# One more seven-product piece in the first pair, x low parts by accumulating transfers, and piece 1 carried, in a graph layer with a row norm

**Profile.** The page is one execution under the profiler, slowest core; times in us unless marked ns, Lnnn a source line. Parts: engine busy times, 40 slices in busy tenths (PEclk is TensorE's granted clock), DMA queues, the critical chain, the costliest instruction groups (busy, mean ns, idle before and its releaser), DMA issues.

```text
span 366.0 us, 4395 instructions
## 1 busy us (share of the span) xinstructions
PE 359.0 (98%) x1696; PEld 301.0 (82%) x1696; DVE 337.3 (92%) x413; ACT 221.0 (60%) x218; POOL 10.7 (3%) x16
## 2 busy tenths in 40 slices
PE   8999999999999999999999999999999999999993
PEld 6888888888898888888888888888889888888892
DVE  4799999987999999998997999999998999999886
ACT  5768468383683677456656368765476367848012
POOL 0000000000210000000101000000011000000000
PEclk9999999999999999999999999999999999999999
DMA  7999788635879978693398996964487997845002
GB/s 226 394 405 403 251 324 321 231 112 234 225 244 278 381 279 316 213 360 117 121 223 201 348 383 251 342 250 178 143 203 257 256 381 282 341 135 213 1 2 115
DMA packets 21812, 90.98 MB, mean 249 GB/s; under 512 B 2464, under 2 KB 3744, under 8 KB 13856
## 3 DMA queue, kind: packets, MB, share of 16 engines
q1 hardware_dynamic: 18912, 79.96, 58.0%
q0 software_dynamic: 1728, 6.29, 9.8%
q10 hardware_dynamic: 1152, 4.46, 3.2%
HBM read 80.22 MB, written 4.19 MB: 231 GB/s over the span
## 4 chain that ended last, share of the span: by engine, by line
PE 98%; DVE 1%; issue 0%; DVEq 0%; ACT 0%; ACTq 0%
PE banks L891 86%; PE banks L979 6%; PE banks L940 4%; PE banks L885 1%; PE banks L924 1%; PE banks L1036 0%; DVE rows_x L857 0%; DVE stats L726 0%; DVE rows_x L829 0%; DVE last_std L871 0%; DVEq L150 0%; ACT last_half_std L553 0%; DVE idle L761 0%; DVE last_moments L862 0%; DVE last_rstd L875 0%
## 5 line engine op out<-in xcount | busy, mean ns | idle before, releaser
L891 PE MATMUL banks<-adj_lo,x_hi 128*128 128x512 f32 (+1 forms) x373 | 142.6, 382 | 0.0
L891 PE MATMUL banks<-adj_hi,x_hi 128*128 128x512 f32 (+1 forms) x373 | 142.6, 382 | 0.0
L891 PE MATMUL banks<-adj_hi,x_lo 128*128 128x512 f32 (+1 forms) x370 | 141.4, 382 | 0.0
L891 PEld LDWEIGHTS banks<-adj_lo,x_hi 128*128 128x128 f32 x373 | 70.1, 188 | 13.5
L891 PEld LDWEIGHTS banks<-adj_hi,x_hi 128*128 128x128 f32 x373 | 70.1, 188 | 13.5
L891 PEld LDWEIGHTS banks<-adj_hi,x_lo 128*128 128x128 f32 x370 | 69.6, 188 | 13.6
L420 ACT ACTIVATE adj_hi<-adj_raw 128x2048 fp32r<-128x2048 f32 x33 | 62.4, 1906 | 15.0 <-PE banks L891 8.7
L431 ACT ACTIVATE adj_hi<-adj_raw 128x1024 fp32r<-128x1024 f32 x26 | 27.6, 1063 | 59.6 <-DVE adj_raw L581 59.6
L628 DVE TENSOR_TENSOR adj_lo<-adj_raw,adj_hi 128x1024 fp32r<-128x1024 f32 x52 | 61.3, 1220 | 0.5
L622 DVE TENSOR_TENSOR adj_lo<-adj_raw,adj_hi 128x2048 fp32r<-128x2048 f32 x25 | 56.9, 2287 | 2.5 <-ACT adj_hi L420 2.1
L632 DVE TENSOR_TENSOR sum_lo<-adj_sum,sum_hi 128x1536 fp32r<-128x1536 f32 x26 | 45.7, 1756 | 1.8
(11 more groups left out here) (111 smaller groups left out, 390.0 us busy)
## 6 DMA issues: line engine op xcount, KB each, us to landing
adj_raw<-adj_cols SPq DMA_DIRECT2D x59, 1024.0 KB, 5.8
rows_x<-x_pieces SPq DMA_DIRECT2D x31, 256.0 KB, 5.5
adj_lo<-adj_raw POOLq DMA_DIRECT2D x12, 512.0 KB, 5.7
z<-x_cols SPq DMA_DIRECT2D x16, 256.0 KB, 7.1
out<-rows_x ACTq DMA_DIRECT2D x3, 1024.0 KB, 4.1
adj_raw<-adj_cols SPq DMA_DIRECT2D x11, 256.0 KB, 6.2
adj_raw<-adj_cols SPq DMA_DIRECT2D x4, 512.0 KB, 9.3
out<-rows_x ACTq DMA_DIRECT2D x1, 768.0 KB, 3.3
```

The costliest lines, as they stand in the source:

```text
L891: mm = nc.tensor.matmul(ps, xp, ap, start=(first and i == 0), stop=(last and i == 2))
```

**Starting point.**

- median of 3 runs: 367.69 us (367.45 to 371.16)
- the profiled execution's own time, its span: 367.82 us, 366.0 us
- TensorE busy: 359.0 us (98%)
- VectorE busy: 337.3 us (92%)
- ScalarE busy: 221.0 us (60%)
- granted TensorE clock, mean: 0.999
- waits of TensorE matmuls, all: 1.2 us, once, at the start
- `x_lo` subtraction, VectorE: 0.69 us each, 15 times
- `adj_lo` subtraction of a whole piece, VectorE: 2.29 us each, 25 times
- raw `adj` piece, issue to landing: 5.8 us

**Computes.**

```python
support = x @ weight
y = (1.0 - t) * support + t * (adj @ support)
out = layernorm(x + y)          # over the 256 features, eps 1e-5
```

**Change tried.** Piece 12 of pair 0 becomes a seven-product piece. The low parts of x pieces 10, 12, 13, 14 and 15 are made as those of carried pieces are: ScalarE writes minus the high part, and a transfer adds the raw rows. For pieces of pair 0 with seven products, ScalarE's work on the next x piece moves between the two casts of the `adj` piece. Piece 1 of pairs 1 to 3 is carried too, and ScalarE handles it right after piece 0, ahead of `keep_p1`.

```diff
@@ -33,10 +33,12 @@
 
 SA, SB, SC = range(3)
 F4, F5, F6, F7 = range(4)
-SEVEN = ((9, 11, 14), (3, 5, 6, 8, 9, 11, 12, 14), (3, 5, 6, 8, 9, 11, 12, 14), (3, 5, 6, 8, 9, 11, 12))
-
-
-CARRIED = ((), (2, 4), (2, 4), (2, 4))
+SEVEN = ((9, 11, 12, 14), (3, 5, 6, 8, 9, 11, 12, 14), (3, 5, 6, 8, 9, 11, 12, 14), (3, 5, 6, 8, 9, 11, 12))
+
+
+CARRIED = ((), (1, 2, 4), (1, 2, 4), (1, 2, 4))
+
+X_CARRIED = (10, 12, 13, 14, 15)
 
 
 FORMED = (5, 6, 8, 9, 11, 12, 14, 3)
@@ -134,6 +136,11 @@
 
     return len([i for i in range(place % RAW, place + 1, RAW)
                 if RING[i][2] == "raw" and (RING[i][0] > 0 or RING[i][1] >= HEAD and RING[i][1] not in HALVED)])
+
+
+def x_lows(k):
+
+    return len([1 for j in range(k + 1) if j not in X_CARRIED])
 
 
 def carries(q, k):
@@ -231,6 +238,8 @@
         minus_hi_made = sem("minus_hi_made")
         carried_landed = {k: [sem(f"carried_landed{k}_{i}") for i in range(2)] for k in CARRIED[1]}
         banks_free = sem("banks_free")
+        x_minus_made = sem("x_minus_made")
+        x_carried_landed = {k: sem(f"x_carried_landed{k}") for k in X_CARRIED}
         lo_made = sem("lo_made")
         used = sem("used")
         sums_used = sem("sums_used")
@@ -302,7 +311,9 @@
 
             def load_x(k):
                 if k >= STAGE:
-                    sp.wait_ge(x_lo_made, k + 1 - STAGE)
+                    if k - STAGE in X_CARRIED:
+                        sp.wait_ge(x_carried_landed[k - STAGE], 16)
+                    sp.wait_ge(x_lo_made, x_lows(k - STAGE))
                 sp.dma_start(rows_x[:, (k % STAGE) * PIECE:(k % STAGE + 1) * PIECE, :],
                              x[k].rearrange("p (i f) -> p i f", i=PIECE)).then_inc(x_landed[k % STAGE], 16)
 
@@ -355,7 +366,9 @@
                         sp.wait_ge(sums_used, SUMS[q - 1, SPARE])
                         load_weight(w_again)
                     if q == 1 and k < 2:
-                        sp.wait_ge(x_lo_made, PIECES)
+                        sp.wait_ge(x_lo_made, x_lows(PIECES - 1))
+                        for j in X_CARRIED:
+                            sp.wait_ge(x_carried_landed[j], 16)
                         load_rows(0, 4 * k)
                         load_rows(0, 4 * k + 2)
                     if 0 < q < PAIRS - 1 and k >= ROWS_AT:
@@ -374,6 +387,11 @@
         @block.gpsimd
         def _(pool):
 
+            for i, k in enumerate(X_CARRIED):
+                pool.wait_ge(x_minus_made, i + 1)
+                pool.dma_start(x_lo[:, k * PIECE:(k + 1) * PIECE, :].bitcast(F32),
+                               rows_x[:, (k % STAGE) * PIECE:(k % STAGE + 1) * PIECE, :],
+                               accum_op=ALU.add).then_inc(x_carried_landed[k], 16)
             made = 0
             for q in range(PAIRS):
                 for k in CARRIED[q]:
@@ -427,6 +445,8 @@
                     return
                 nc.scalar.activation(adj_hi[:, s, A11:A22 + 1, :], adj_raw[:, n % RAW, A11:A22 + 1, :],
                                      ACT.Copy).then_inc(hi_made, 1)
+                if q == 0:
+                    x_high(k + 1)
                 act.wait_ge(sums_made, SUMS[q, k])
                 nc.scalar.activation(adj_hi[:, s, A21:A12 + 1, :], adj_raw[:, n % RAW, A21:A12 + 1, :],
                                      ACT.Copy).then_inc(hi_made, 1)
@@ -442,6 +462,10 @@
                     nc.scalar.activation(x_hi[:, k * PIECE:(k + 1) * PIECE, :],
                                          rows_x[:, (k % STAGE) * PIECE:(k % STAGE + 1) * PIECE, :],
                                          ACT.Copy).then_inc(x_hi_made, 1)
+                if k in X_CARRIED:
+                    nc.scalar.activation(x_lo[:, k * PIECE:(k + 1) * PIECE, :],
+                                         rows_x[:, (k % STAGE) * PIECE:(k % STAGE + 1) * PIECE, :],
+                                         ACT.Copy, scale=-1.0).then_inc(x_minus_made, 1)
 
             def f_high(k):
                 f = FORMED.index(k)
@@ -496,8 +520,10 @@
                 for k in range(PIECES):
                     if q == 0 and k < HEAD:
                         x_high(k)
-                    if q > 0 and k == Z_AT:
+                    if q > 0 and k == 0:
                         high(q, k)
+                        high(q, k + 1)
+                    elif q > 0 and k == Z_AT:
                         high(q, k + 1)
                         z_high(q - 1)
                     elif (q == 0 or k != Z_AT + 1) and (q < PAIRS - 1 or k != LAST + 1):
@@ -505,7 +531,8 @@
                     if q == PAIRS - 1 and k == LAST:
                         high(q, LAST + 1)
                     if q == 0 and HEAD - 1 <= k < PIECES - 1:
-                        x_high(k + 1)
+                        if k not in SEVEN[0]:
+                            x_high(k + 1)
                         if k + 1 in FORMED and k + 1 != LATE:
                             f_high(k + 1)
                     if q == 1 and k + 1 == LATE:
@@ -648,7 +675,7 @@
                 nc.vector.tensor_tensor(f_raw[:, f, F4, :], b21, f_raw[:, f, F6, :], ALU.add).then_inc(f_made, 1)
 
             def x_low(k):
-                if k > 0:
+                if k > 0 and k not in X_CARRIED:
                     stage = slice((k % STAGE) * PIECE, (k % STAGE + 1) * PIECE)
                     dve.wait_ge(x_hi_made, k + 1)
                     nc.vector.tensor_tensor(x_lo[:, k * PIECE:(k + 1) * PIECE, :], rows_x[:, stage, :],
@@ -994,6 +1021,8 @@
 
             def aggregate(q, k):
 
+                if q == 0 and k in X_CARRIED:
+                    pe.wait_ge(x_carried_landed[k], 16)
                 if q == 0 and k < HEAD:
                     head(k)
                     return
@@ -1003,7 +1032,7 @@
                 if q > 0 and k == 0:
                     pe.wait_ge(banks_free, q)
                 if q == 0:
-                    pe.wait_ge(x_lo_made, k + 1)
+                    pe.wait_ge(x_lo_made, x_lows(k))
                 if q == 0 and k in HALVED:
                     pe.wait_ge(lo_made, LO[q, k] - 1)
                     plain(q, k, BY_TILE[:2])
```

**Effect.** The edit cost 4.4% of the run time.

The changed kernel takes 384.85 us (384.12 to 386.77, 6 runs) against 367.64 us (6 runs): a ratio of 1.0444, 95% interval 1.0387 to 1.0501, so 17.2 us slower. The profiled execution took 384.35 us, with a span of 382.5 us against 366.0 us.

What follows compares the result with a forecast made beforehand. TensorE was taken to bound the kernel: 367.69 - 0.68 us for three matmuls fewer gives 367.0 us if nothing waits, about 367.5 to 369 us if the first border slips; predicted 367.1 us, between 366.6 and 369.2 us.

Steps and rivals of the forecast that it cites:

- The step that failed: Pairs 1 to 3: carrying piece 1 leaves TensorE's work as it was and spares VectorE three subtractions of 2.29 us.
- comes free early enough: At the borders after the first, piece 1's buffer was said to be free in time for its load; no size given.
- TensorE bounds the kernel, and three matmuls fewer give 0.68 us: First pair: TensorE carries 98% of the chain; one piece falls from 24 to 21 matmuls at 0.227 us, saving 0.68 us.
- The x low parts in time: Pair 0: five x low parts wait for transfers of about 5.7 us, but were ready 5 to 8 us ahead.
- The copy of the joint bank comes late at the first border: Border of pairs 0 and 1: 1.46 us to spare; fits if piece 1 lands by 81 us, else about 367.5 to 369 us.
- The strongest slower case, 374.3 us: Piece 1 lands late at all three borders, TensorE waiting up to 2.4 us at each; slower by over 1% got 5%.

**Why the prediction was wrong.**

The prediction was 367.1 us, 366.6 to 369.2 us, and 93% for within 1%; the kernel took 384.85 us, 4.4% slower.

**The main cause.** Carrying piece 1, that is making its low part by a copy and a transfer, takes a second place in the ring of five raw buffers, right where pieces 2 and 4 of the same pair already take two each. The raw load of piece 3 then waits until piece 0 of its own pair is used, about one piece later than before: at the border of pairs 1 and 2 it starts at 187.37 us, takes 8.89 us, and VectorE stands idle for 7.73 us, until 196.28 us. Piece 3 and the carried piece 4 come late one after the other, and TensorE waits. That place alone, added to the kernel before with no cast and no transfer, took 390.6 us against 367.7 us. The same place at piece 10 took 367.7 us, no change. With pieces 1 and 4 carried in place of 1, 2 and 4, the changed kernel went from 384.9 to 374.8 us.

**The step that failed.** The prediction said that carrying piece 1 leaves TensorE's work as it was and relieves VectorE by 2.29 us at each border, so that only piece 1 itself could be late, or the copy of the joint bank behind it. It put the cost of the second ring place at nothing; of buffers it said only that piece 1's own "comes free early enough". The work was counted rightly and the buffers were not: the diff's shortest line, `CARRIED`, also lengthens the ring's list, through `ring()`, and so moves the wait of every later load. The prediction did not ask which load each place now waits for. The place alone cost 22.9 us in the kernel before, and the whole change 17.2 us. Busy time is no measure of that: VectorE did 5.3 us less work in all, and the kernel lost 17 us.

**TensorE bounds the kernel, and three matmuls fewer give 0.68 us.** The first part held, and it is why nothing could hide: each wait of TensorE is lost time. The matmuls went from 1696 to 1693, and the gain is about right in size on TensorE: with the changes to pair 0 alone, the last normalizations began 0.84 us earlier. The kernel as a whole showed none of it: 367.8 us, ratio 0.9985 (0.9954 to 1.0016), a difference that such an interval cannot settle.

**The x low parts in time.** Right. With pair 0's changes alone TensorE waited for nothing but its start, though these transfers took 7.2 us there at the median.

**The copy of the joint bank comes late at the first border.** Right in kind. ScalarE's copy of the bank now stood behind its work on piece 1, and the prediction had it in time if piece 1 landed by 81 us. In the kernel before, piece 1's load was issued at 79.22 us and took 6.3 us, so the trace already spoke against it. In the changed kernel it was issued at 77.55 us and took 6.8 us; ScalarE's cast began at 84.36 us, and TensorE waited 2.3 us for the banks there and 0.3 us at the next border. But it was not the main thing: with the old order of ScalarE the changed kernel took 386.8 us (381.5 to 389.3).

**The strongest slower case, 374.3 us.** It named that same copy, at all three borders. It was too small and for the wrong reason, as the prediction saw no way for piece 3 or 4 to be late. That the kernel with pieces 1 and 4 carried took 374.8 us is a coincidence: its waits for the banks were 3.0 us in all, and not 7.3 us.

**What a carried piece 1 costs beside its place.** With pieces 1 and 4 carried, the ring as long as before, the kernel took 374.8 us; with ScalarE's old order too, 375.0 us. In the first TensorE waits 2.7 us for the banks at the first border, in the second 3.7 us for piece 1's transfer, which takes 11.97 us where the median before was 5.7 us. At that border piece 1 has too little time for a load, a cast, two negated copies and a transfer, whichever goes first.

**How short waits grew.** At the border of pairs 1 and 2 TensorE also lost time after its wait. This is the granted clock in three stretches of the changed kernel (stretch, length, busy us of matmuls and their number, clock, DMA share, GB/s):

```profile
205.00:210.50 5.50, 4.83 (x21) 1.00 0.92 262
210.50:214.60 4.10, 0.23 (x2) 0.93 1.05 273
214.60:217.30 2.70, 2.70 (x6) 0.50 1.03 304
```

TensorE stood from 210.5 to 214.6 us, and then ran at half the clock, the 1.2 GHz level, for 2.7 us, with one matmul every 0.43 us and not 0.227 us. Over the changed kernel 7 matmuls started so, 1.4 us lost; with the second place for piece 1 added alone to the kernel before, 25 did, 5.0 us. The Trainium skill, "TensorE: Matmul & The Clock Gate", section "What's actually happening", says that the array has these two levels and falls to the lower after it was idle. The trace agrees: the granted clock was 0.50 right behind the wait of 3.9 us.

**What stays open.** How much of the 8.9 to 12.5 us of the slow loads and transfers is contention. With the second place for piece 1 added alone to the kernel before, no transfer was added, and yet the load took 8.83 us and piece 4's transfer 12.47 us, so the added traffic is not needed for it. The kernel before has such times too: at the same border its load of piece 4, issued at 183.65 us, took 9.3 us, and its slowest half of a carried transfer 10.2 us, and TensorE did not wait. What is new in the changed kernel is the late start; that the delayed loads bunch with the transfers is argued, not shown. The Trainium skill, "DMA: Bandwidth & Descriptors", section "Issuing engines are not separate DMA queues", says that transfers started by ScalarE, SyncE or GpSimd run on the same 16 DMA engines and interleave. The DMA share of 1.03 to 1.05 in the rows above agrees with busy engines there; no run here varied the traffic alone, so none shows what the interleaving costs.

**What to carry to other kernels.**

Where a change gives a tile one more buffer, write down the ring before and after, place by place, and for each later load what it now waits for; a load that moves behind the piece being computed can cost several us, whatever the busy times say. The same place cost nothing at piece 10, where the neighbours take one each, and 23 us at piece 1, where two others stand and the pair before is being finished. A path that swaps an engine's work for a longer one (here 2.29 us of VectorE for two copies and a transfer) needs a piece with time to spare: the first pieces behind a border have the least.

**What the runs showed of the hardware.**

The accumulating transfer of 512 KB within the core's memory took 4.5 to 10.2 us before, 5.7 us at the median, and 4.5 to 13.5 us in the changed kernel, 6.7 us at the median. The longest lay at the borders, with raw loads of 1 MB in the same stretch. One of 256 KB was hardly faster: 3.3 to 9.0 us in the changed kernel, 6.7 us at the median.

TensorE's clock fell to half also after a short stand: with the second place for piece 1 added alone to the kernel before, it waited 1.9 us at 112.7 us, and its clock was 0.50 from 115.7 to 118.7 us. In the changed kernel a wait of 2.3 us at 90 us was followed by no matmul at the slow spacing, and neither was one of 2.7 us, also at 90 us, with pieces 1 and 4 carried. So the length of the wait alone did not decide it.
